# Folding keys into query weights and values into output weights in the first cross-attention

## The diff under test

The query weights of a pair are multiplied by the block-diagonal keys (`fold_a`), so that the score of a unit is h times folded weights; a unit is now one token tile and four pairs instead of two tiles and two pairs. The block-diagonal values are multiplied by the output weights (`fold_b`), so that the turned probabilities themselves are split and enter the output projection. `fold_a` runs in the self-attention, in `beside` and after the last pair's projections; `fold_b` between the self-attention and the first scores. ScalarE rounds and VectorE subtracts the folded weights; GpSimd no longer splits the chunks `xq0` and `out1`. The context's values are projected by pair and transposed, as the keys are. At the start GpSimd waits until both halves are modulated (`h_dve` 8), ScalarE rounds `v0_0`, and VectorE takes the low part of `qk0_0a`. The tables' loads are issued two chunks later.

```diff
-FF_BANKS = [0, 1, 7, 6]
+FF_BANKS = [6, 7, 0, 1]
+FOLD_BANKS = [0, 1, 6, 7]
...
         add_chunk(f"qk0_0{'ab'[part]}", a["w_qk0"][0, :, at], [t[:, at] for t in qk_or_ff],
-                  rounds="act")
-    add_v(0, 0)
+                  rounds="act", rests=("dve", "pool")[part])
+    add_v(0, 0, rounds="act")
...
-    add_xq(0, (sig[0].v_proj, 2 * TT))
+    add_folded("xq0", sig[1].a_proj)
...
-    add_out(1, (out_done, outs_before(1, 0)), rounds="act")
+    add_folded("out1", sig[1].b_proj)
...
-            if c.index == SLOTS:
+            if c.index == SLOTS + 2:
                 for dst, name in TABLES:
...
# GpSimd
-        do_split("qk0_0a", "qk0_0b", "v0_0", "v0_1")
+        pool.wait_ge(h_dve, 8)
+        do_split("qk0_0b", "v0_0", "v0_1")
...
-        do_split("xq0_0", "xq0_1", "ff0_0", "ff0_1")
+        do_split("ff0_0", "ff0_1")
         norm_std(2)
         add_bias(1, 0)
         norm_std(3)
         add_bias(1, 1)
-        units = 2 * HP // 2
-        for g in range(units):
+        do_split("ff0_2")
+        for g in range(HP):
             cross_normalise(pool, "pool", 1, g)
-            do_split(*{0: ["out1_0"], 1: ["out1_1"], 2: ["ff0_2"], 3: ["ff0_3"], 4: ["v1_0"]}.get(g, []))
+            if g == 0:
+                do_split("ff0_3")
...
# TensorE, self-attention
                 if s + 1 < HP:
                     next_qk(s + 1, 1 - a)
+                elif a == 0:
+                    beside_read(6)
+                    fold_a(1, 1)
+                else:
+                    pe.wait_ge(sig[1].a, 4)
+                    ctx_turn()
...
         def beside(s):
-            if s in (2, 3):
-                ctx_keys(0, s - 2, PROJ_BANK)
-            if s in (4, 5):
-                ctx_values(0, s - 4, PROJ_BANK)
+            for c in range(2):
+                if s == 2:
+                    ctx_keys(0, c, PROJ_BANK, c)
+                if s == 3:
+                    ctx_turned_values(c, PROJ_BANK)
+            if s in (4, 5, 6):
+                fold_a(*divmod(s - 4, KT))
...
+        def fold_a(c, kt):
+            chunk = chunks[f"xq0_{c}"]
+            pe.wait_ge(*chunk.arrived)
+            for i in range(HP // 2):
+                at = i * D + kt * P
+                ins = mm(bank[PROJ_BANK][:, i * P:i * P + P], chunk.raw[:, at:at + P],
+                         k_diag[:, c * HP // 2 + i, :], start=True, stop=True)
+            ins.then_inc(sig[1].a_proj, 1)
+
+        def fold_b(f):
+            chunk = chunks[f"out1_{f // 2}"]
+            pe.wait_ge(*chunk.arrived)
+            if f >= 2:
+                pe.wait_ge(sig[1].b, f - 1)
+            for i in range(2):
+                at = (2 * (f % 2) + i) * D
+                ins = mm(bank[(O_BANK, PROJ_BANK)[f % 2]][:, i * D:i * D + D], v_diag[:, 2 * f + i, :],
+                         chunk.raw[:, at:at + D], start=True, stop=True)
+            ins.then_inc(sig[1].b_proj, 1)
...
+        def ctx_turned_values(c, to):
+            by_pair(chunks[f"ctx_v0_{c}"], 0, to, c).then_inc(sig[1].ctx_v_proj, 1)
...
+        def folded_score(g):
+            z, (t, c) = sig[1], divmod(g, 2)
+            if g >= 4:
+                pe.wait_ge(z.shifted, g - 3)
+            elif g >= 2:
+                pe.wait_ge(z.b, g + 1)
+            at = c * CHUNK
+            w = [[p[:, at + kt * (CHUNK // 2):at + (kt + 1) * (CHUNK // 2)] for p in v_or_xq_w]
+                 for kt in range(KT)]
+            mm_parts(bank[cross_score_bank(1, g)][:, :], w,
+                     [[y[:, kt, t * P:t * P + P] for y in h] for kt in range(KT)],
+                     h_low(norm_of(1, t // HT)), True).then_inc(z.scores, 1)
...
+        def folded_out(t):
+            inner_ready(1, 2 * t + 1)
+            if t >= HT:
+                pe.wait_ge(sig[1].shifted, 3 + t)
+            out_begin(1, t, HP // 2, (sig[1].inner, 2 * t + 1))
+            inner_ready(1, 2 * t + 2)
+            out_end(1, t, HP // 2, (sig[1].inner, 2 * t + 2))
...
# TensorE, cross-attention
+        fold_b(0)
+        fold_b(1)
         h_ready(2)
-        front_q(1, 0)
-        front_q(1, 1)
...
+        pe.wait_ge(sig[1].a, 4)
+        folded_score(0)
+        fold_b(2)
+        folded_score(1)
+        fold_b(3)
+        norm_turn(3)
+        folded_score(2)
+        folded_score(3)
+        cross_turn(1, 0)
+        h_ready(3)
+        folded_score(4)
+        cross_turn(1, 1)
+        folded_score(5)
+        cross_turn(1, 2)
+        folded_out(0)
+        folded_score(6)
+        cross_turn(1, 3)
+        folded_score(7)
+        cross_turn(1, 4)
+        folded_out(1)
+        cross_turn(1, 5)
         norm_turn(4)
-        out_half(1, 1, units)
+        folded_out(2)
+        cross_turn(1, 6)
+        cross_turn(1, 7)
+        folded_out(3)
...
# VectorE
+        def a_low(n):
+            dve.wait_ge(sig[1].a_high, n + 1)
+            at = slice(n * (CHUNK // 2), (n + 1) * (CHUNK // 2))
+            dve.tensor_tensor(v_or_xq_w[1][:, at], bank[PROJ_BANK][:, :], v_or_xq_w[0][:, at],
+                              ALU.subtract).then_inc(sig[1].a, 1)
...
         h_out(0)
+        rest("qk0_0a")
         h_out(1)
...
+        b_low(0)
+        b_low(1)
+        norm_apply(3)
+        cross_max(1, 0)
+        cross_shift(1, 0)
+        b_low(2)
+        cross_max(1, 1)
+        cross_shift(1, 1)
+        cross_sum(1, 0)
+        cross_recip(1, 0)
+        b_low(3)
+        h_out(3)
+        for g in range(2, HP):
             cross_max(1, g)
             cross_shift(1, g)
+            cross_sum(1, g - 1)
+            cross_recip(1, g - 1)
+            if g >= 3:
+                folded_turned_low(g - 3)
+            if g == HP - 2:
+                renew(1, 0)
...
# host
-        a[f"w_xq{n}"] = in_chunks(by_tile(cross[n][0]))
+        a[f"w_xq{n}"] = in_chunks(by_tile(cross[n][0]) if n else by_partition(cross[n][0].T))
```

More of the change, by code:

```diff
@@ L58, in out_bank @@
         return PROJ_BANK if k == 3 and t == 0 else t
-    return (CROSS_TURN_BANKS if k == 1 and t >= HT else LN_BANKS)[t % HT]
+    return (FOLD_BANKS if k == 1 and t >= HT else LN_BANKS)[t % HT]
 def ln_bank(m, kt):
@@ L76, in number, with cross_q_bank, cross_score_bank, cross_o_bank @@
     return engines[:g + 1].count(engines[g])
-def cross_q_bank(k, g):
-    if k == 4 and g >= 2:
+def cross_q_bank(g):
+    if g >= 2:
         return LN_BANKS[g - 2]
     return O_BANK if g == 1 else PROJ_BANK
+def cross_score_bank(k, g):
+    return FOLD_BANKS[g % 4] if k == 1 else g % 2
 def self_o_bank(k, g):
     return PROJ_BANK if k == 0 and g == 2 * HP - 2 else O_BANK
-def cross_o_bank(k, g):
-    return PROJ_BANK if (g % 2 if k == 4 else g == HP - 2) else O_BANK
+def cross_o_bank(g):
+    return PROJ_BANK if g % 2 else O_BANK
 class Signals:
@@ L225, in build @@
             s.ctx_v = sem(f"{name}_ctx_v")
-            s.q_proj = sem(f"{name}_q_proj")
-            s.q = sem(f"{name}_q")
+            if k == 1:
+                s.a_proj, s.a_high, s.a = (sem(f"{name}_{n}") for n in ("a_proj", "a_high", "a"))
+                s.b_proj, s.b_high, s.b = (sem(f"{name}_{n}") for n in ("b_proj", "b_high", "b"))
+                s.turned_high = sem(f"{name}_turned_high")
+            else:
+                s.q_proj = sem(f"{name}_q_proj")
+                s.q = sem(f"{name}_q")
+                s.probs_t = sem(f"{name}_probs_t")
+                s.o = sem(f"{name}_o")
+                s.o_high = sem(f"{name}_o_high")
             s.scores = sem(f"{name}_scores")
@@ L355, in build @@
             add_ctx(1, n, c)
-    add_v(1, 1, (sig[1].q_proj, 8))
+    add_v(1, 1, (sig[1].scores, HP))
     add_qk(1, 0, (sig[2].up, FT + 2))
@@ L620, in out_begin @@
         def out_begin(k, t, n, low_done):
-            for c in range(2):
-                pe.wait_ge(*chunks[f"out{k}_{c}"].done)
+            if k == 1:
+                pe.wait_ge(sig[1].b, HP // 2)
+            else:
+                for c in range(2):
+                    pe.wait_ge(*chunks[f"out{k}_{c}"].done)
             out_part(k, t, range(n), low_done, ends=False)
@@ L821, in self_attention @@
                 begin(0)
+                pe.wait_ge(ctx_ready, 2)
                 weigh(g - 1)
@@ L871, in beside_read @@
+            if s in (4, 5, 6):
+                fold_a(*divmod(s - 4, KT))
         def beside_read(s):
             pe.wait_ge(sig[0].q, s + 2)
[L874 to L884, removed]
+            if s == 2:
+                pe.wait_ge(sig[1].ctx_k, 4)
@@ new lines, in beside_read, with ctx_turn @@
+            if s == 3:
+                pe.wait_ge(sig[1].ctx_v, 2)
+            if s in (4, 5, 6):
+                pe.wait_ge(sig[1].a, s - 3)
+        def ctx_turn():
+            pe.wait_ge(ctx_steps, 3)
+            for c in range(2):
+                ins = pe.transpose(bank[PROJ_BANK][0:CP, P + c * J:P + c * J + J],
+                                   ctx_norm[:, c * CP:c * CP + CP], ident[0:J, 0:J])
+            ins.then_inc(ctx_turned, 1)
+        def fold_a(c, kt):
```

(191 more changed lines are left out.)

90 lines of the change are left out of this document (31 added, 59 removed).

## The computation

```python
h = _ada_ln(x, t, n2_w, n2_b)                    # layer norm, times (1 + scale), plus shift
q = (h @ q2).reshape(b, n, 16, 64)
k = (context @ k2).reshape(b, 64, 16, 64)
v = (context @ v2).reshape(b, 64, 16, 64)
sim = einsum('bihd,bjhd->bhij', q, k) * 64 ** -0.5
attn = softmax(sim)
out = einsum('bhij,bjhd->bihd', attn, v).reshape(b, n, 1024)
x = out @ o2_w + o2_b + x
```

## The kernel as it stood

| | |
|---|---|
| time, median of 3 (lowest, highest) | 386.69 us (386.19, 386.76) |
| profiled execution: its time / span in the trace, slowest core | 389.15 us / 387.1 us |
| spans of the eight cores | 381.6 to 387.1 us |
| TensorE busy | 363.6 us (94%) |
| VectorE busy | 289.9 us (75%) |
| ScalarE busy | 235.5 us (61%) |
| GpSimd busy | 224.5 us (58%) |
| chain that ended last: TensorE, VectorE, ScalarE | 77%, 12%, 6% |

### Its profile

One profiled execution on the slowest core, in us unless ns is written; L12 is line 12 of the kernel. 1 busy time (PEld: TensorE's weight loads), 2 busy tenths in 40 slices (PEclk: granted clock), 3 DMA queues, 4 the chain that ended last, 5 costly groups with the idle time before them and its releaser, 6 DMA issues.

```text
span 387.1 us, 7240 instructions; the slowest of 8 cores (381.6 to 387.1 us)
## 1 busy us (share of the span) xinstructions
PE 363.6 (94%) x2624; PEld 299.2 (77%) x2624; DVE 289.9 (75%) x625; ACT 235.5 (61%) x519; POOL 224.5 (58%) x326
## 2 busy tenths in 40 slices
PE   4598999999999999999999999899999989899987
PEld 4576777777767678998999999767766657797976
DVE  3976399889999973676847987889888974687462
ACT  1456578676887862388346318258888996513471
POOL 5994920032379993379623669668588950626450
PEclk9899999999999999999999999999999999998888
DMA  7951002104135131013200234200011111030000
GB/s 196 301 169 54 3 0 83 54 2 136 44 122 164 56 108 56 2 54 116 79 0 2 83 115 163 104 2 23 34 54 57 54 57 54 3 110 0 2 0 27
DMA packets 8834, 26.53 MB, mean 69 GB/s; under 512 B 1216, under 2 KB 2528, under 8 KB 8800
## 3 DMA queue, kind: packets, MB, share of 16 engines
q1 hardware_dynamic: 8512, 25.87, 20.9%
q10 hardware_dynamic: 288, 0.21, 0.3%
HBM read 25.82 MB, written 0.26 MB: 67 GB/s over the span
## 4 chain that ended last, share of the span: by engine, by line
PE 77%; DVE 12%; ACT 6%; issue 2%; DMA 2%; POOL 1%; SPq 0%; DVEq 0%; ACTq 0%
PE bank L587 36%; PE bank L706 11%; PE bank L693 11%; PE bank L673 9%; PE bank L960 3%; PE bank L931 2%; PE bank L889 2%; ACT probs L1231 2%; DMA x<-x_dram 2%; ACT probs L1245 1%; DVE h_low L1494 1%; PE bank L947 1%; DVE h_low L1497 1%; PE bank L935 1%; DVE h_t L1488 1%
## 5 line engine op out<-in xcount | busy, mean ns | idle before, releaser
L1231 ACT ACTIVATE probs<-bank,neg_max 128x512 f32<-128x512 f32 x96 | 65.7, 699 | 11.4 <-DVE neg_max L1696 11.4
L1696 DVE TENSOR_REDUCE neg_max<-bank 128x1 f32<-128x512 f32 x96 | 61.1, 679 | 9.3 <-PE bank L673 9.2
L1238 ACT ACTIVATE probs_t_or_rot<-bank 128x512 f32<-128x512 f32 x72 | 41.8, 606 | 27.0 <-PE bank L693 27.0
L693 PEld LDWEIGHTS bank<-ident,probs 128*128 128x128 f32 x384 | 42.1, 140 | 15.7 <-issue 7.3
L693 PE MATMUL bank<-ident,probs 128*128 128x128 f32 x384 | 52.5, 278 | 1.2 <-ACT probs_t_or_rot L1238 0.7
L706 PE MATMUL bank<-probs_t_or_rot,v_or_q 128*64 128x256 f32 x384 | 46.7, 385 | 0.2
L437 POOL TENSOR_TENSOR qk_or_ff_low<-stage,qk_or_ff_high 128x256 fp32r<-128x256 f32 x56 | 42.0, 783 | 0.9 <-ACT qk_or_ff_high L1145 0.5
L587 PE MATMUL bank<-h_high,qk_or_ff_high 128*128 128x256 f32 (+1 forms) x150 | 38.4, 338 | 4.3 <-DVE h_high L1492 3.5
L1716 DVE TENSOR_SCALAR probs<-probs,recips 128x512 f32<-128x512 f32 x64 | 39.1, 616 | 1.1
L587 PE MATMUL bank<-h_low,qk_or_ff_high 128*128 128x256 f32 (+1 forms) x150 | 36.2, 324 | 2.4 <-DVE h_low L1497 2.4
L706 PEld LDWEIGHTS bank<-probs_t_or_rot,v_or_q 128*64 128x64 f32 x384 | 25.8, 136 | 15.2 <-issue 4.8
(11 more groups left out here) (154 smaller groups left out, 889.7 us busy)
## 6 DMA issues: line engine op xcount, KB each, us to landing
stage<-w_out_dram SPq DMA_DIRECT2D x12, 512.0 KB, 3.8
stage<-w_qk_dram SPq DMA_DIRECT2D x7, 512.0 KB, 5.3
stage<-w_ff_dram SPq DMA_DIRECT2D x6, 512.0 KB, 4.0
stage<-ada_w_dram SPq DMA_DIRECT2D x5, 512.0 KB, 3.8
stage<-w_v_dram SPq DMA_DIRECT2D x4, 512.0 KB, 5.8
stage<-w_xq_dram SPq DMA_DIRECT2D x4, 512.0 KB, 4.0
stage<-ctx_k_dram SPq DMA_DIRECT2D x4, 384.0 KB, 3.9
stage<-ctx_v_dram SPq DMA_DIRECT2D x4, 384.0 KB, 6.0
```

Source lines behind the costliest of these rows:

```text
L693: ins = pe.transpose(bank[TURN_BANKS[i % 2]][:, jt * P:jt * P + P], probs[:, i, jt * P:jt * P + P], ident[:, :])
L1231: act.activation(probs[:, i, :], bank[SCORE_BANKS[i]][:, :], ACT.Exp, bias=neg_max[:, n % 8:n % 8 + 1], scale=1.0, accum_out=sums[:, n % 8 ...
L1238: act.activation(probs_t(nq)[:, i % 2, :, it * P:it * P + P], bank[TURN_BANKS[i % 2]][:, :].rearrange("p (j i) -> p j i", j=JT), ACT.Copy) ...
L1696: dve.tensor_reduce(neg_max[:, n % 8:n % 8 + 1], bank[SCORE_BANKS[i]][:, :], AX.X, ALU.max, negate=True).then_inc(z.neg_max, 1)
```

## A guess before measuring

TensorE was taken to set the pace, with VectorE becoming the limit in cross-attention. Terms: -5.5 there, +4.7 in self-attention, -2.2 at the start, sum -3.0, so 383.7 us, 8 times in 10 between 380.0 and 387.2.

## On the chip

Change in run time: +9.2%.

| | before | changed |
|---|---|---|
| time, median (lowest) | 386.75 us (386.19) | 423.0 us (421.35) |
| ratio of the changed kernel to before, 95% interval | | 1.0923 (1.0895 to 1.095) |
| span of the profiled execution, slowest core | 387.1 us | 420.9 us |
| TensorE busy | 363.6 us | 368.6 us |
| VectorE busy | 289.9 us | 288.7 us |

A forecast was written before the change was run, and what follows sets the result against it.

The forecast's parts named there:

- What the folding adds to self-attention: In self-attention, where TensorE never idles: folding the keys and taking the values by pair cost 4.7 us more together.
- The added work itself: In self-attention: 16 key-fold products, 3.6 us, and values by pair at 1.93 us for 0.91; together 4.7 us.
- the last group: In self-attention: the last quarter of the 3.6 us of key-fold products, claimed to lie in a gap of the last pair.
- The cross-attention: Layer one's cross-attention: TensorE falls to about 32 us, VectorE limits at 33 to 34; stretch about 38 us, 5.5 less.
- The start: At the start: with GpSimd silent, some eight VectorE operations save 2.9 us, less 0.7 for a split: 2.2 us.
- The way to the other side: In self-attention VectorE delays subtractions, holding TensorE's bank; cross-attention returns only 2 us; 388.5 us, slower given 0.16.

## Afterwards

### Why the prediction was wrong

It forecast 383.7 us, faster; the kernel took 423.0. **The main cause of the 36 us is that the change asks for two weight loads before they can have been issued.** TensorE stood still 9.3 us for the context's value weights and 10.9 us for the query weights, and came back at a granted clock of 0.50. With only these consumers one pair later the kernel took 399.1 us for 423.0; with only two waits for the same loads put into the kernel before, one execution took 410.6 us for 388.3.

- **What the folding adds to self-attention, forecast +4.7 us, measured +36.1 between the traces.** This is the step that failed. It priced the moved products by their durations and placed them on a full TensorE, and did not ask when their operands arrive; of arrivals it said only that at the start the splits seem to be in time. Four staging slots are refilled by one queue in program order. The value loads stand behind a chunk of query and key weights (`qk0_3`), which needs the slot of a modulation weight that VectorE sums as its last act in pair 3, and TensorE uses the values at the end of pair 3. The query weights stand behind the slot freed at the end of pair 4 and are used at the end of pair 4. Before, the values were used at the ends of pairs 4 and 5 and the query weights after self-attention, so the same queue, in the same order, left no wait above 1.5 us. Whether another order of the loads would do as well as later consumers was not tried.
- **The direct waits are 20.2 us of it; the clock makes about 8 more.** Behind the first wait the value products took 7.06 us (3.71 at a granted clock of 1.00, in the kernel with later consumers and the feed-forward split moved), the scores 2.86 (1.58) and the first turns 1.90 (1.02); behind the second the fold took 2.04 (1.09), the scores 2.86 (1.58), the first turns 1.51 (1.02). Not all of it hangs on the waits: with the consumers one pair later, the scores behind the value products took 2.86 us too, at 0.52. The Trainium skill, "TensorE: Matmul & The Clock Gate", Part 1, has an idle TensorE fall to 1.2 GHz and return to 2.4 with sustained work; by that rule, the trace agrees, with 0.50 granted in the 7.1 us after the wait.
- **The added work itself, 4.7 us, was undersized.** With loads in time and the feed-forward split moved, self-attention with its folds took 146.6 us for 137.8, 8.8 more. Two of the four groups of fold products cost 1.09 us for a forecast 0.89; the last group, forecast to fit into a gap, came on top; the scores right after the key products took 2.6 us for 1.6 at a lowered clock, with the turns behind them another 0.6; one gap of 1.4 us, for which the profile shows no releaser, is not explained.
- **The cross-attention, forecast 38 us and 5.5 less than before, took 47.8, 4.6 more.** The products went as foreseen (TensorE busy 35.8 us for 42.8) and VectorE's busy time too (33.0 us for a forecast 33 to 34). What failed was to call VectorE the limit and give 4 us for hand-overs. GpSimd's split of a feed-forward chunk holds up the second normalisation 4.1 us, which leaves TensorE idle 5.4 us; it then waits 4.2 us for the next norm; the mean clock of the stretch is 0.85. In the kernel with later consumers, moving that split and its rounding took the time from 399.1 to 392.9 us and the stretch from 47.2 to 42.4 us, still 4.4 above the forecast. The waits that remain take TensorE and VectorE in turn; which order would remove them was not tried.
- **The start, forecast -2.2 us, came out at that, its size in part by luck.** Alone on the kernel before it gives 2.2 us (386.1 for 388.3). The cause is as forecast: one VectorE multiplication takes 0.42 us with GpSimd silent and 0.94 beside its splits. The Trainium skill, "SBUF — State Buffer", under "SBUF: two separate sides", says that GpSimd and a VectorE instruction with two SBUF inputs take turns on one pair of ports, whole instructions at a time; the trace agrees, as the multiplication takes more than twice as long, while an operation that reads PSUM took 0.41 us beside the splits. But eight times that difference is 4.2 us, not the 2.9 that the forecast put: from its first multiplication to its last low part VectorE took 9.6 us before and 5.7 with the new start and the split that it takes over, 3.9 less. Only 2.1 of them reached the first scores there, as the chain then ends in 4.5 us of TensorE's products back to back and no longer in VectorE.
- **The way to the other side, forecast as VectorE holding TensorE's bank in self-attention (388.5 us), is not what happened.** With the consumers later, the same subtractions run on the same VectorE and no wait above 1.5 us is left.
- **Part of what the tables show is not the change.** The part behind the cross-attention is 3.5 us shorter with the same program, at a mean granted clock of 1.00 for 0.96.

Of the 36 us, then: about 25 by the two loads with the slow clock behind them, about 6.5 by the misplaced split, and about 4 left in the kernel that has both mended (a ratio of 1.0103, 1.0065 to 1.0141), where the start's gain of 2.2 is already in. As it stands, the folding itself costs more in self-attention (8.8 us) than it returns in cross-attention (0.8 us by the traces).

### What to carry to other kernels

Before moving a product earlier, find the load that feeds it and walk the queue backwards: which slot does it take, what frees that slot, and what frees the slots of all loads ahead of it in the queue. If one of those releases stands in the same step as the product, the engine can stand still for the whole of the load, as here for 6.02 and 7.12 us of load and the issues before it, and TensorE paid some 8 us again in clock. An off-path split on GpSimd is harmless only where nothing behind it in GpSimd's program is on the path; ask the same of the rounding that the split waits for.

### What was not expected of the hardware

A drop of the granted clock without an idle gap. In the changed kernel the 32 instructions of the key products, 64 columns each, ran back to back for 4.07 us from 66.49, with TensorE 4.00 us busy of 4.00, and the clock of the scores behind them was 0.54. Windows of the changed kernel:

```profile
66.50:70.50 4.00, 4.00 (x33) 3.88 (x34) 1.38 (x4) 0.95 (x4) 0.00 (x0) 0.90 0.00 0
70.50:73.30 2.80, 2.80 (x14) 1.84 (x13) 2.57 (x5) 0.00 (x0) 0.00 (x0) 0.54 0.00 0
```

The 16 such instructions of before in one place (1.93 us) had no such drop: its clock is 1.00 from 66 to 76 us. Nor did it come each time: with the consumers one pair later, the value products ran 3.98 us without a gap at 0.92 and the scores behind them at 0.52; in the kernel with both repairs they took 3.71 us at 1.00 and the scores after them 1.58. Why it comes at one time and not at another was not settled.

The kernel before shows a third value at its end. Windows of before:

```profile
350.00:360.00 10.00, 9.15 (x52) 7.54 (x51) 6.84 (x12) 4.82 (x9) 7.69 (x11) 0.81 0.00 0
```

It is neither of the two levels, and it goes with that kernel's longer tail, 184.8 us for 181.3. The Trainium skill, "TensorE: Matmul & The Clock Gate", Part 1, names 13/16 as a third state, set for a whole die by a limit on peak current; by that, the trace agrees in size and extent: 0.81 stands at the end of all four cores of this die (from about 346 us of their own spans on two, from about 378 on the other two) and on none of the other die. What set it off so late, with TensorE busy 94% of the span, no run here shows. The changed kernel's slowest core shows 1.00 as the mean of its whole tail.
